# Attention maxima split into blocks of four heads for every pair of both layers, with all engine orders, banks and engines re-planned, on eight Trainium2 cores

**Trace summary.** How to read it: one execution, slowest core, us unless ns; L and a number is a source line. 1 busy time by engine, 2 the same in 40 slices (tenths; PEclk the granted TensorE clock), 3 DMA queues, 4 the chain that set the end, 5 groups by cost and what they waited for, 6 DMA issues and landing times.

```text
span 359.7 us, 9314 instructions; the slowest of 8 cores (354.9 to 359.7 us)
## 1 busy us (share of the span) xinstructions
PE 325.7 (91%) x3584; PEld 242.6 (67%) x3584; DVE 309.8 (86%) x1008; ACT 243.5 (68%) x531; POOL 204.7 (57%) x206
## 2 busy tenths in 40 slices
PE   0999999999999798299999999999999898979696
PEld 0766677676577576178778888788878685857454
DVE  3799989998989999579897967755789999999995
ACT  3683876664465877489999653656546698999950
POOL 4029436376738995347666435314354667797770
PEclk9999999999999899679999999999999999999999
DMA  7994216101400036909687420010000009186994
GB/s 181 300 318 130 67 67 194 70 3 22 132 3 0 3 59 122 196 22 138 94 126 156 89 66 2 2 46 1 2 2 0 2 5 139 39 120 99 163 153 176
DMA packets 57645, 31.55 MB, mean 88 GB/s; under 512 B 51712, under 2 KB 54272, under 8 KB 57600
## 3 DMA queue, kind: packets, MB, share of 16 engines
q1 hardware_dynamic: 55152, 21.91, 32.1%
q10 hardware_dynamic: 2448, 9.05, 9.0%
HBM read 16.79 MB, written 1.57 MB: 51 GB/s over the span
## 4 chain that ended last, share of the span: by engine, by line
PE 64%; DVE 15%; ACT 7%; DMA 6%; POOL 4%; issue 3%; SPq 1%; DVEq 0%; ACTq 0%
PE psum L1148 19%; PE psum L1149 18%; PE psum L1150 18%; DMA eT<-e 4%; PE psum L1177 4%; ACT scores L1116 4%; PE psum L1223 4%; DVE scores L937 3%; POOL e L638 3%; DMA stage_w<-weights 2%; DVE w_lo L659 2%; ACT e L997 1%; DVE hT L772 1%; DVE abs_h L945 1%; DVE p_lo L723 1%
## 5 line engine op out<-in xcount | busy, mean ns | idle before, releaser
L1148 PE MATMUL psum<-w_hi,hT 128*128 128x384 f16 x264 | 86.3, 327 | 2.5 <-DVE max_h L937 1.4
L1149 PE MATMUL psum<-w_lo,hT 128*128 128x384 f16 x264 | 86.2, 327 | 0.0
L1150 PE MATMUL psum<-w_hi,hT 128*128 128x384 f16 x264 | 86.1, 326 | 0.0
L1148 PE MATMUL psum<-hT,w_hi 128*128 128x256 f16 x288 | 80.1, 278 | 1.9 <-DVE hT L772 1.5
L1149 PE MATMUL psum<-hT,w_hi 128*128 128x256 f16 x288 | 79.9, 278 | 0.0
L1150 PE MATMUL psum<-hT,w_lo 128*128 128x256 f16 x288 | 79.8, 277 | 0.0
L1116 ACT ACTIVATE scores<-scores,max_h 128x128 f32<-128x128 f32 x192 | 59.7, 389 | 1.1 <-DVE abs_h L945 1.0
L638 POOL TENSOR_TENSOR e<-scores,e 128x512 f16<-128x512 f32 x39 | 45.9, 1191 | 25.3 <-ACT e L997 19.1
L571 POOL TENSOR_TENSOR rstd<-sigma,power 128x2 f32<-128x2 f32 (+1 forms) x33 | 23.8, 724 | 32.2 <-DVE sigma L691 30.8
L1148 PEld LDWEIGHTS psum<-w_hi,hT 128*128 128x128 f16 x264 | 25.8, 98 | 19.1 <-DVE max_h L937 1.6
L1150 PEld LDWEIGHTS psum<-w_hi,hT 128*128 128x128 f16 x264 | 25.9, 98 | 17.2 <-issue 0.2
(11 more groups left out here) (128 smaller groups left out, 875.7 us busy)
## 6 DMA issues: line engine op xcount, KB each, us to landing
stage_w<-weights ACTq DMA_DIRECT2D x13, 576.0 KB, 4.3
stage_w<-weights SPq DMA_DIRECT2D x6, 576.0 KB, 8.7
out<-work SPq DMA_DIRECT2D x8, 192.0 KB, 2.0
x_cur<-x SPq DMA_DIRECT2D x3, 384.0 KB, 8.4
row<-rows SPq DMA_DIRECT2D x1, 960.0 KB, 12.2
eT<-e SPq DMA_TRANSPOSE x48, 3.9
row<-rows SPq DMA_DIRECT2D x1, 576.0 KB, 10.0
row<-rows ACTq DMA_DIRECT2D x1, 576.0 KB, 4.4
```

The lines of the kernel that those rows point to most:

```text
L1148: nc.tensor.matmul(dst, lhs[0], rhs[0], start=first, stop=False)
L1149: nc.tensor.matmul(dst, lhs[0], rhs[1], start=False, stop=False)
L1150: return nc.tensor.matmul(dst, lhs[1], rhs[0], start=False, stop=last)
```

**Starting point.**

| what | value |
|---|---|
| span of the slowest core; of all cores | 359.7 us; 354.9 to 359.7 us |
| TensorE busy | 325.7 us, 91% |
| VectorE busy | 309.8 us, 86% |
| ScalarE busy | 243.5 us, 68% |
| GpSimd busy | 204.7 us, 57% |
| chain that ended last | PE 64%, DVE 15%, ACT 7%, DMA 6%, POOL 4%, issue 3% |
| transpose eT<-e, median from issue to landing, x48 | 3.9 us |
| one copy eh on ScalarE, on VectorE | 621 ns, 402 ns |
| one remainder el on GpSimd, on VectorE | 1191 ns, 789 ns |
| steps zg and zo on VectorE, mean of one | 952 ns |

**Computes.**

```python
def _L1_gnn_ref(input_graph, adj, Wq, bq, Wk, bk, Wv, bv, beta):        # attention of the stack, kernel layer 2
    q = _split_heads(input_graph @ Wq + bq)                             # 12 heads of 32
    k = _split_heads(input_graph @ Wk + bk)
    v = _split_heads(input_graph @ Wv + bv)
    scores = jnp.einsum('bhqd,bhkd->bhqk', q, k) / jnp.sqrt(jnp.asarray(HD, input_graph.dtype))
    adj_e = adj[:, None, :, :]
    scores = scores + beta * adj_e
    scores = jnp.where(adj_e > 0, scores, jnp.asarray(-9000000000000000.0, scores.dtype))
    probs = jax.nn.softmax(scores, axis=-1)
    out = jnp.einsum('bhqk,bhkd->bhqd', probs, v)
...
def _L3_gnn_ref(x, encoding_bias, Wq, Wk, Wv, bv, Wo, bo):              # the second attention, kernel layer 5
    a = jnp.einsum('bnhd,bmhd->bhnm', q, k) * SCALE + encoding_bias[:, None, :, :]
    pad_mask = jnp.all(a == 0, axis=-1)
    a = jnp.where(pad_mask[..., None], -jnp.inf, a)
    a = jax.nn.softmax(a, axis=-1)
    a = jnp.nan_to_num(a)
    o = jnp.einsum('bhnm,bmhd->bnhd', a, v).reshape(B, N, HIDDEN)
    return o @ Wo.T + bo
...
h = jnp.maximum(_layernorm(x, axis=-1), 0.0)
x = x + _L0_gnn_ref(h, adj, ...)      # two graph convolutions: kernel layers 0, 1
h = jnp.maximum(_layernorm(x, axis=-1), 0.0)
x = x + _L1_gnn_ref(h, adj, ...)      # attention: kernel layer 2
h = jnp.maximum(_layernorm(x, axis=-1), 0.0)
x = x + _L2_gnn_ref(h, adj, ...)      # two directed graph layers: kernel layers 3, 4
h = jnp.maximum(_layernorm(x, axis=-1), 0.0)
x = x + _L3_gnn_ref(h, adj, ...)      # attention: kernel layer 5
```

**Change tried.** Every ma and sn step of both attention layers becomes a step for one block of four heads: ma goes from 24 to 48 steps (the same 192 instructions over 128x128), sn from 24 to 48, each one instruction, now over four maxima. A block's exponentials then wait for that block's maxima alone. The order of the steps of all five streams, the PSUM banks, and for some steps the engine are other ones: on VectorE there are 10 eh for 7, 5 el for 9, 4 zg for 1 and 2 zo for none, and on GpSimd 43 el for 39. The loads of weights 15, 16 and 17 stand elsewhere in ScalarE's queue. A memset of the last 64 columns of each PSUM bank is added on VectorE at the start, with a wait of TensorE for it.

```diff
--- before.py
+++ after.py
@@ -70,111 +70,115 @@
...
     "sync": (
-        "ldx.0.1 ldx/0.0.0 lda.0.1 ldx/1.0.0 ldt.0.3 ldw.0.0 lda.0.2 ldx.0.2 ldw.1.0 ldt.0.1 ldb.0.0 lda.0.0 ldw.2.0 "
-        "ldr.0.0 ldw.3.0 ldt.0.0 ldx.0.3 ldr.1.0 ldw.4.0 ldw.5.0 lda.0.3 ldt.0.2 tr02.2.0 tr00.2.0 tr10.2.0 tr11.2.0 "
-        "tr12.2.0 tr01.2.0 tr02.2.1 tr00.2.1 tr10.2.1 tr01.2.1 tr12.2.1 tr11.2.1 tr02.2.2 tr01.2.2 tr00.2.2 tr10.2.2 "
...
+        "ldx.0.1 ldx/0.0.0 lda.0.1 ldx/1.0.0 ldt.0.1 lda.0.2 ldw.0.0 ldb.0.0 ldw.2.0 ldx.0.2 ldw.1.0 lda.0.0 ldr.0.0 "
+        "ldt.0.2 ldx.0.3 ldt.0.0 ldw.3.0 lda.0.3 ldw.5.0 ldt.0.3 ldr.1.0 ldw.4.0 tr10.2.0 tr00.2.0 tr12.2.0 tr01.2.0 "
...
     "tensor": (
...
-        "hr.1.3@01 hs.1.3@23 sc0.2.0@4567 T.2.1@01 sc1.2.0@4567 k.2.1@01 cx.1.3@45 q.2.1@23 v.2.0@01 T.2.2@45 v.2.1@23 "
-        "sc1.2.1@0145 q.2.2@67 sc0.2.1@0145 pv1.2.0@6 pv0.2.0@7 k.2.2@01 T.2.3@23 v.2.2@67 q.2.3@12 sc0.2.2@0345 T.3.0@67 "
...
-        "pv0.5.2@1 wo0.5.1@4 OT1.5.2@3 OT0.5.2@1 pv1.5.3@5 wo1.5.1@2 wo0.5.2@1 OT1.5.3@5 pv0.5.3@4 wo1.5.2@1 OT0.5.3@4 "
...
+        "hr.1.3@34 hs.1.3@67 sc0.2.0@0134 T.2.1@56 sc1.2.0@0134 k.2.1@56 cx.1.3@01 q.2.1@23 v.2.0@45 T.2.2@12 v.2.1@67 "
+        "sc1.2.1@0123 q.2.2@45 sc0.2.1@0123 pv0.2.0@4 pv1.2.0@5 k.2.2@01 T.2.3@45 v.2.2@23 q.2.3@45 sc0.2.2@0167 T.3.0@23 "
...
+        "pv0.5.2@2 wo1.5.1@6 OT1.5.2@4 wo0.5.1@0 OT0.5.2@2 wo1.5.2@4 pv1.5.3@2 wo0.5.2@1 pv0.5.3@0 OT1.5.3@1 OT0.5.3@0 "
...
     "scalar": (
...
-        "zy.1.2 Ah.1.3 hlh.1.3 qh.2.0 wh.13.0 ln.2.1 wh.14.0 hrh.1.3 Th.2.1 sn0.2.0 ex02.2.0 eh02.2.0 ex00.2.0 sn1.2.0 "
-        "eh00.2.0 ex11.2.0 ex10.2.0 ex12.2.0 eh11.2.0 ex01.2.0 eh10.2.0 kh.2.1 ln.2.2 vh.2.0 qh.2.1 ldw.15.0 Th.2.2 "
-        "eh12.2.0 eh01.2.0 vh.2.1 zy.1.3 ldw.16.0 ldw.17.0 sn1.2.1 ex12.2.1 ex10.2.1 eh12.2.1 qh.2.2 sn0.2.1 eh10.2.1 "
...
+        "wh.12.0 qh.2.0 kh.2.0 zy.1.2 ldw.15.0 hrh.1.3 ln.2.1 wh.14.0 Th.2.1 sn02.2.0 sn00.2.0 ex02.2.0 ex00.2.0 sn01.2.0 "
...
+        "eh10.2.2 sn00.2.3 sn02.2.3 mlh.3.0 ex02.2.3 ex00.2.3 ex01.2.3 mrh.3.0 ln.3.1 sn11.2.3 ldw.16.0 sn12.2.3 ldw.17.0 "
...
     "vector": (
...
-        "sm4.1.3 zs.1.2 hlb.1.3 qb.2.0 Al.1.3 dg.1.3 wl.12.0 qw.2.0 hrb.1.3 ma0.2.0 Tl.2.1 ma1.2.0 hsb.1.3 xu.1.2 wl.13.0 "
...
+        "sm3.1.3 sm4.1.3 xa.2.1 qb.2.0 dg.1.3 Al.1.3 sb2.2.3 wl.12.0 xs.2.1 qw.2.0 hrb.1.3 hsb.1.3 ma01.2.0 ma02.2.0 "
+        "ma00.2.0 Tl.2.1 ma11.2.0 ma12.2.0 ma10.2.0 eh00.2.0 xu.1.2 wl.13.0 x0.2.2 kb.2.1 xa.2.2 cc.1.3 xs.2.2 cb.1.3 "
+        "qb.2.1 el01.2.0 wl.14.0 ca.1.3 Tl.2.2 vl.2.0 zs.1.3 ma12.2.1 ma10.2.1 zg.1.3 ma11.2.1 qb.2.2 ma01.2.1 ma02.2.1 "
...
     "gpsimd": (
...
-        "zo.1.2 hrl.1.3 el02.2.0 el00.2.0 xb.2.1 xv.2.2 xp.2.2 kw.2.1 el10.2.0 qw.2.1 cp.1.3 zs.1.3 zg.1.3 zo.1.3 "
...
+        "cp.1.1 zg.1.1 zo.1.1 cp.1.2 hll.1.3 zs.1.2 xv.2.1 xp.2.1 kw.2.0 zg.1.2 hrl.1.3 zo.1.2 am.1.3 el00.2.0 el02.2.0 "
+        "el10.2.0 xv.2.2 xp.2.2 kw.2.1 el12.2.0 qw.2.1 cv.1.3 cp.1.3 el11.2.0 zo.1.3 el12.2.1 xp.2.3 xg.2.0 el11.2.1 "
...
@@ -347,6 +351,7 @@
         turned = [[sem(f"turned{j}{c}") for c in range(C)] for j in range(J)]
         hT_turned = [sem(f"hT_turned{p}") for p in range(PAIRS)]
         stored = sem("stored")
+        psum_cleared = sem("psum_cleared")
         cleared, ident_ready, masks_ready, fills_ready = (sem("cleared"), sem("ident_ready"), sem("masks_ready"),
                                                           sem("fills_ready"))
 
@@ -652,6 +657,8 @@
             nc.vector.memset(power[:, 0, :], -0.5).then_inc(fills_ready, 1)
             nc.vector.memset(power[:, 1, :], 0.5).then_inc(fills_ready, 1)
             nc.vector.memset(power[:, 2, :], -1.0).then_inc(fills_ready, 1)
+
+            nc.vector.memset(psum[:, :, BANK - P // 2:BANK], 0.0).then_inc(psum_cleared, 1)
 
             BIASED = {"hlb": "bl", "hrb": "br", "hsb": "bs", "hhb": "bh", "vb": "bv"}
 
@@ -1177,6 +1184,7 @@
                 return nc.tensor.transpose(dst, src, ident[:, :])
 
             pe.wait_ge(ident_ready, 1)
+            pe.wait_ge(psum_cleared, 1)
             for kind, s, p, graphs, banks in steps_in("tensor"):
                 base, digits = kind.rstrip("0123456789"), kind[len(kind.rstrip("0123456789")):]
                 j = int(digits[0]) if digits else 0
```

**Predicted.** TensorE, busy 91% of the span, was taken as the bound; hole -4, clock -1, added work +1 and other orders -1 summed to -5 us, giving 357.0 us, range 351.0 to 362.5.

**Effect.** New time over old: 1.0103, so slower.

The changed kernel takes 365.36 us in the median of 11 runs, the kernel before 362.02 us in 11 runs taken with them; the ratio is 1.0103, 95% interval 1.0078 to 1.0128. By the ratio it is 3.7 us slower, where 5 us faster was forecast. Medians are over all runs, while ratios, and differences in us worked out from them, leave out slow executions (a die at a lower clock, or a time over 1.5% above the fastest), two of 11 here and three of 11 of the kernel before. The kernel before was run again beside the experiments, with a median of 363.42 us beside the first four and 361.48 us beside the last two, and each ratio is to the runs beside it. The profiled execution took 363.25 us, with core spans from 359.0 to 361.5 us.

What follows compares the result with a forecast made beforehand.

Steps and rivals of the forecast that it cites:

- The hole in layer 2: TensorE's 6.6 us wait for pair 0's transposes, slowed by three weight loads; moving them was counted as 4 us less.
- The 1 us for the clock: Behind the layer 2 hole, the slow clock costs about 2.2 us; half was expected back, 1 us.
- Elsewhere I expect the new orders to cancel: All other stretches: new orders cancel, with up to 1 us better from earlier exponentials; counted as -1 us.
- The price of added work: 5 us of small ScalarE steps and about 5 us net more on VectorE; 1 us on the path, mostly layer 5.
- The forecast way to the other side: Moved loads hit pairs 2 and 3's transposes, hole and slow clock return, VectorE costs 2 us: about 364 us; slower 0.15.

Runs made afterwards that it cites:

- the first four: Changed kernel with two layer 0 steps moved; kernel before with block maxima alone, or weight loads alone; kernel before's first part ahead of changed order: ratios 1.0022, 1.0076, 1.007, 1.0116.
- the last two: Changed kernel with the two layer 0 steps moved, plus three later shifts back on GpSimd (ratio 1.0031), or low halves of weights 13 and 14 cut (1.003).

**Why the prediction was wrong.**

**The cause of the measured outcome.** The change was to make the kernel 5 us faster and made it 3.7 us slower (ratio 1.0103, interval 1.0078 to 1.0128). Most of that is one misplaced step in layer 0: the shift of pair 3 was moved from GpSimd to VectorE, ahead of the combination of pair 0 that TensorE's next product waited for. VectorE stood idle for 1.70 us for GpSimd, then sat 1.59 us in an instruction that else takes 0.16, and TensorE waited 2.0 us on all eight cores. With this shift put behind the combination, and the GpSimd step that feeds it behind one other, the kernel took 364.83 us beside 363.42 us of the kernel before, ratio 1.0022 (0.998 to 1.0065): 0.8% or 2.9 us less, uncertain by some 1.8 us. The two moves were not tested apart.

**The hole in layer 2: right.** I had read TensorE's long wait for transposed weights as contention with three weight loads, worth 4 us and 1 us more for the clock. In the changed kernel these transposes land in 3.2 us for 7.5 in the median, the wait is gone, and the stretch around it is 3.5 us shorter in the median of the cores, 6.0 us (10.3 to 4.3) between the slowest cores of the two profiles; the clock in it is 1.00 for 0.67. With the loads alone moved in the old order it was 4.2 us shorter. The Trainium skill, DMA: Bandwidth & Descriptors, section "Queues, rings and completion order", says that a DMA engine takes turns between its queues by whole packets; the traces fit this, without showing the turns, in that a transpose landed in 3.2 us with no load beside it and at worst in 15.1 us beside loads, on the slowest core with the loads alone moved. The 1 us for the clock can't be read apart: in the 9 us behind, the clock is 1.00 for 0.76, but new waits make that stretch longer.

**"Elsewhere I expect the new orders to cancel": this is the step that failed.** The sum had -1 us for all other orders. Measured on TensorE, layer 0 took 3.0 us more, layer 2 took 2.0 us more ahead of its second pair and 2.2 us more ahead of layer 3, and all the rest except the hole gave back 0.6 us. That is 6.6 us more, where this term and 1 us for added work came to nothing together, against 3.5 us from the hole. I had looked at one idle stretch in the trace of before and priced nothing else of five rewritten lists. In the two full lists it could be seen that the shift of pair 3 (xs.0.3) left GpSimd's list and stood in VectorE's ahead of the combination (cc.0.0), and that its source on GpSimd (xp.0.3) had gone behind two long mask products (am.0.0, am.0.1); and that in ScalarE's list a normalization of layer 2 (ln.2.1) had gone behind a copy of layer 1 (hrh.1.3).

**The price of added work: not seen where it was put.** I took 5 us of elementwise work moved to VectorE and 5 us of small ScalarE steps as 1 us on the path, mostly in layer 5. Splitting the maxima alone, in the old order, cost 2.8 us (ratio 1.0076, 1.0038 to 1.0114), 1.6 us of it in the second attention, where TensorE's wait for ScalarE's normalization grew from 1.3 to 2.1 us. In the changed kernel that stretch is as long as before, 58.9 us, so that in its order they cost nothing there. In layer 2 VectorE's amount of work did not set the time either: with 3.5 us of other work left out there, and the two steps moved, TensorE gained 0.6 us and the ratio was 1.003 (0.9998 to 1.0062), no less than without.

**The forecast way to the other side did not happen in the changed kernel's profile, and did in two relatives.** I had feared that the moved loads would hit later transposes. In the changed kernel's profile the landings of pairs 2 and 3 took at most 6.8 us on any core, and TensorE did not wait. With the loads alone moved in the old order, one landed in 15.1 us, four cores waited 3.4 to 4.0 us, and the kernel was 0.7% slower. With the loads as in the changed kernel and the two early steps moved, TensorE waited 2.5 us for a transpose on one core of eight and then had a mean granted clock of 0.66 over 5 us; this core had a span of 364.0 us and the others 358.1 to 360.0 us, so there the feared way did set the time of the profiled execution.

**What stays open.** With the two steps mended the kernel is level with the one before (1.002 to 1.003 in three variants, each interval reaching below 1.000), so the 3.5 us of the hole are still spent. In the median core they go to the new waits in layer 2, 4.2 us. On the core that sets the time the moved loads can take as much again (96.0 us for 92.0 from layer 3 to layer 5 in the one profile that shows it); how often they do is not known, and no run tried another place for them in the new order. Three later shifts put back on GpSimd got back 0.6 us. That the rest of the waits in layer 2 is ScalarE's and VectorE's order (ln.2.1 behind hrh.1.3, which waited 2.38 us; other steps among the maxima that free TensorE's banks) is read from the trace; no run tested it.

**What to carry to other kernels.**

When lists of in-order engines are rewritten, price the tokens that changed place ahead of something TensorE waits for, not only the hole that the rewrite seems to be for: here one 0.16 us step in front of a ready one made TensorE wait 2.0 us, more than half of the 3.5 us that the removed hole gave. For each step that changes its engine, ask what it waits for at its new place and what stands ready behind it. And a load that is taken out of one burst of transposes can land in another: look at the landing times on all cores, for the slowest of them is the time.

**What the runs showed of the hardware.**

A VectorE instruction over 128x2 with both inputs in SBUF took 1.59 to 1.60 us when a GpSimd instruction had started just ahead of it, and ended with it (39.62 + 1.59 = 41.21 us on VectorE, 39.56 + 1.64 = 41.20 us on GpSimd); otherwise it took 0.16 us. It happened to two shifts per core in the kernel before (0.93 and 1.60 us) and to five in the changed kernel (four of 1.53 to 1.60 us and one of 1.11 us), on all eight cores. The Trainium skill, SBUF — State Buffer, section "SBUF: two separate sides", calls the port pair that the two engines share an exclusive lock, held for a whole instruction, also between a VectorE instruction with two SBUF inputs and a GpSimd instruction that reads SBUF; the trace agrees, with ends that are 0.01 us apart here.

The landing of a transpose beside loads differed between cores of the same program: with the loads alone moved, TensorE waited 3.6 us on core 2 and not at all on core 7.
